# Attention and routed experts on one core: a reordered step, one root for a norm's factor, and a bias row rounded elsewhere

## What was changed

In the step k = 30 ScalarE rounds the probabilities ahead of the context of k - 2, and VectorE takes the low halves in the same order; so far only k = 31 had this order. The second square is now the product under the common root, (var + eps) * eps + var, with no division by the first square; its power -0.5 is the whole factor, and what was the product of the two roots is gone. The deviation that undoes the factor is square times root, one linked product more in `way_back`. The bias row of the values is rounded whole by ScalarE, and VectorE only subtracts. One drain of turned weights (n = 10) on ScalarE goes behind the last gate's exponential and the load of the square root's table.

```diff
--- before.py
+++ after.py
@@ -146,12 +146,10 @@
         mv = sb("mv", [P, BLOCK_TILES, 2])
         squares = sb("squares", [P, 2, BLOCK_TILES, 1])
         roots = sb("roots", [P, 2, BLOCK_TILES, 1])
-        rvar = sb("rvar", [P, BLOCK_TILES, 1])
-        inner = sb("inner", [P, BLOCK_TILES, 1])
+        deviation2 = sb("deviation2", [P, BLOCK_TILES, 1])
         minus_half = sb("minus_half", [P, 2, BLOCK_TILES, 1])
         ones32 = sb("ones32", [P, P])
         gate = sb("gate", [P, BLOCK_TILES, 1])
-        both = sb("both", [P, BLOCK_TILES, 1])
         pay = sb("pay", [P, BLOCK_TILES, ROW])
         pay_last = sb("pay_last", [P, BLOCK_TILES, ROW])
         yT = sb("yT", [P, 2, BLOCK])
@@ -230,6 +228,7 @@
         wq_split = sem("wq_split")
         wk_split = sem("wk_split")
         wv_split = sem("wv_split")
+        bv_hi_ready = sem("bv_hi_ready")
         bv_split = sem("bv_split")
         wout_split = sem("wout_split")
         pool_step = sem("pool_step")
@@ -534,6 +533,9 @@
             act.wait_ge(small_turned, 1)
             act.copy(small[:, 0:2 * C], ps_ctx[:, 0, 0:2 * C]).then_inc(small_ready, 1)
             high_weights(2, 0)
+            act.wait_ge(bv_cleared, 1)
+            act.wait_ge(bv_loaded, 16)
+            act.copy(bv_parts[0:1, :], bv_row[:]).then_inc(bv_hi_ready, 1)
             act.wait_ge(small_ready, 1)
             tanh_qk(0)
             high_weights(0, 1)
@@ -553,11 +555,11 @@
                 exp_scores(k)
                 if k + 1 < GROUPS:
                     tanh_qk(k + 1)
-                if k == GROUPS - 1:
+                if k >= GROUPS - 2:
                     high_probs(k)
                 if k >= 2:
                     high_ctx(k - 2)
-                if k < GROUPS - 1:
+                if k < GROUPS - 2:
                     high_probs(k)
                 if s >= 1 and i == 6:
                     exp_gate(s - 1)
@@ -582,11 +584,11 @@
             high_ctx(GROUPS - 1)
             drain_turned(2)
             tanh_out(BLOCKS - 1)
-            for n in range(3, 11):
+            for n in range(3, 10):
                 drain_turned(n)
             exp_gate(BLOCKS - 1)
             act.activation(sd3[:, 0, :], eps[:], ACT.Sqrt)
-            for n in range(11, 16):
+            for n in range(10, 16):
                 drain_turned(n)
             act.wait_ge(table_ready, 1)
             first_rows = table_row(1, mybir.EngineType.Activation, SLOTS - P, RING)
@@ -641,7 +643,6 @@
             def split_bv(h):
 
                 cols = slice(h * HALF, (h + 1) * HALF)
-                link(dve.tensor_copy(bv_parts[0:1, cols], bv_row[:, cols]))
                 dve.tensor_tensor(bv_parts[32:33, cols], bv_row[:, cols], bv_parts[0:1, cols],
                                   ALU.subtract).then_inc(bv_split, 1)
 
@@ -710,10 +711,8 @@
                 link(last)
                 var = mv[:, :, 1:2]
                 link(dve.tensor_scalar(squares[:, 0], var, EPS, None, ALU.add))
-                dve.reciprocal(rvar[:], squares[:, 0])
-                link(dve.scalar_tensor_tensor(out=inner[:], in0=squares[:, 0], scalar=EPS, in1=var, op0=ALU.mult,
-                                              op1=ALU.add))
-                dve.tensor_tensor(squares[:, 1], inner[:], rvar[:], ALU.mult).then_inc(var_ready, 1)
+                dve.scalar_tensor_tensor(out=squares[:, 1], in0=squares[:, 0], scalar=EPS, in1=var, op0=ALU.mult,
+                                         op1=ALU.add).then_inc(var_ready, 1)
 
             def residual_beside(blk, h):
 
@@ -739,20 +738,20 @@
                 dve.wait_ge(rstd_ready, blk + 1)
 
                 wait(dve, scattered, 16 * BLOCK_TILES * blk)
-                link(dve.tensor_tensor(both[:], roots[:, 0], roots[:, 1], ALU.mult))
                 normed_rows(range(BLOCK_TILES))
                 way_back()
 
             def normed_rows(tiles, rows=pay):
 
                 for t in tiles:
-                    last = dve.tensor_scalar(rows[:, t, 0:D], y[:, t, :], mv[:, t, 0:1], both[:, t, :],
+                    last = dve.tensor_scalar(rows[:, t, 0:D], y[:, t, :], mv[:, t, 0:1], roots[:, 1, t, :],
                                              ALU.subtract, ALU.mult)
                 return last
 
             def way_back(rows=pay):
 
-                dve.scalar_tensor_tensor(out=rows[:, :, BACK:BACK + 1], in0=squares[:, 1], scalar=2.0, in1=roots[:, 1],
+                link(dve.tensor_tensor(deviation2[:], squares[:, 1], roots[:, 1], ALU.mult))
+                dve.scalar_tensor_tensor(out=rows[:, :, BACK:BACK + 1], in0=deviation2[:], scalar=2.0, in1=roots[:, 0],
                                          op0=ALU.mult, op1=ALU.mult)
 
             def centre_centroids():
@@ -832,10 +831,9 @@
             split_first_xT()
             low_weights(0, 0)
             low_weights(1, 0)
-            dve.wait_ge(bv_cleared, 1)
-            dve.wait_ge(bv_loaded, 16)
+            low_weights(2, 0)
+            dve.wait_ge(bv_hi_ready, 1)
             split_bv(0)
-            low_weights(2, 0)
             low_weights(0, 1)
             low_weights(1, 1)
             for m in value_units(-1):
@@ -865,11 +863,11 @@
                 if k >= 1:
                     normalise(k - 1)
                     drain_beside(k)
-                if 2 <= k < GROUPS - 1:
+                if 2 <= k < GROUPS - 2:
                     low_ctx(k - 2)
                 low_probs(k, 0)
                 low_probs(k, 1)
-                if k == GROUPS - 1:
+                if k >= GROUPS - 2:
                     low_ctx(k - 2)
                 for m in value_units(k):
                     if m < GROUPS:
```

## The computation

```python
def proj(W, bias):
    y = jnp.tanh(states @ W + bias)
    return y.reshape(b, s, h, d).transpose(0, 2, 1, 3)
q, k, v = (proj(Wq, bq), proj(Wk, bk), proj(Wv, bv))
alpha = jnp.einsum('bhqd,bhkd->bhqk', q, k) / jnp.sqrt(jnp.float32(d))
alpha = jax.nn.softmax(jnp.where(causal, alpha, lowest), axis=-1)
ctx = jnp.einsum('bhqk,bhkd->bhqd', alpha, v)
attn = jnp.tanh(ctx @ Wo + bo)
x = _layernorm(x + attn)                 # (x - m) / sqrt(v + 1e-5)

aff = x @ centroids.T
es = jnp.argmax(aff, axis=1)             # one expert for each token
gate = sigmoid(aff[es])
h = _layernorm(x, ln_g[e], ln_b[e])      # the second norm of the same row
ye = x + relu(h @ w1[e].T + b1[e]) @ w2[e].T + b2[e]
x = _layernorm(x + gate * ye + (1 - gate) * x)
```

## Where the time went without the edit

| | us |
|---|---|
| measured time, median of three | 299.96 |
| profiled execution, its own time | 300.31 |
| profiled execution, span in the trace | 298.3 |
| TensorE busy (matmuls) | 276.0 (93%) |
| TensorE weight loads | 232.4 (78%) |
| ScalarE busy | 228.6 (77%) |
| VectorE busy | 225.5 (76%) |
| GpSimd busy | 106.9 (36%) |

### Profiler output for the unedited kernel

How to read it: one execution, slowest core, us unless ns; L and a number is a source line. 1 busy time by engine, 2 the same in 40 slices (tenths; PEclk the granted TensorE clock), 3 DMA queues, 4 the chain that set the end, 5 groups by cost and what they waited for, 6 DMA issues and landing times.

```text
span 298.3 us, 7467 instructions
## 1 busy us (share of the span) xinstructions
PE 276.0 (93%) x2830; PEld 232.4 (78%) x2830; DVE 225.5 (76%) x573; ACT 228.6 (77%) x430; POOL 106.9 (36%) x141
## 2 busy tenths in 40 slices
PE   7989999999999999999999999998897779999960
PEld 7668778878878787888778878886686679999960
DVE  1889977766778997877899786788877706988970
ACT  4598888888798788879878888986866608888860
POOL 7025211323232422454342145434116410555552
PEclk9999999999999999999999999999999999999995
DMA  6859999990000000000000000000001056566500
GB/s 199 228 156 339 323 273 273 273 240 2 2 3 0 2 0 3 11 10 11 11 0 2 2 10 11 11 9 2 1 2 38 19 170 220 174 220 207 176 32 1
DMA packets 31719, 27.37 MB, mean 92 GB/s; under 512 B 1771, under 2 KB 25270, under 8 KB 31684
## 3 DMA queue, kind: packets, MB, share of 16 engines
q1 hardware_dynamic: 29828, 24.48, 29.7%
q0 software_dynamic: 1248, 2.14, 2.2%
q10 hardware_dynamic: 608, 0.28, 0.4%
HBM read 9.46 MB, written 11.78 MB: 71 GB/s over the span
## 4 chain that ended last, share of the span: by engine, by line
PE 80%; DVE 9%; ACT 4%; issue 3%; DMA 1%; POOL 1%; POOLq 0%; DVEq 0%; SPq 0%; ACTq 0%
PE ps_work L1010 9%; PE ps_scores L1064 8%; PE ps_work L1012 7%; PE ps_work L1011 7%; PE ps_scores L1267 6%; PE ps_scores L1058 6%; PE ps_work L1005 5%; PE ps_ctx L1093 4%; PE ps_ctx L1095 4%; PE ps_ctx L1094 4%; PE ps_scores L1278 3%; PE ps_proj L1278 3%; PE ps_work L1046 3%; PE ps_proj L1010 2%; PE ps_proj L1012 2%
## 5 line engine op out<-in xcount | busy, mean ns | idle before, releaser
L419 POOL TENSOR_SCALAR_AFFINE_SELECT probs<-probs 128x512 f32<-128x512 f32 x64 | 47.3, 762 | 128.0 <-ACT probs L498 127.9
L498 ACT ACTIVATE probs<-ps_scores,log_factor 128x1024 f32<-128x1024 f32 x64 | 54.3, 902 | 15.2 <-PE ps_scores L1058 15.0
L680 DVE TENSOR_TENSOR p_lo<-probs,p_hi 128x1024 f16<-128x1024 f32 x64 | 58.3, 951 | 3.7 <-ACT p_hi L505 3.6
L505 ACT CAST p_hi<-probs 128x1024 f16<-128x1024 f32 x64 | 50.3, 836 | 0.2 <-POOL probs L419 0.2
L1064 PE MATMUL ps_scores<-w2T 64*128 64x256 f32 x256 | 50.2, 389 | 0.0
L1058 PEld LDWEIGHTS ps_scores<-w2T 64*128 64x128 f32 x256 | 35.5, 186 | 13.1 <-issue 11.2
L1093 PEld LDWEIGHTS ps_ctx<-v_hi,p_hi 128*128 128x128 f16 x384 | 34.7, 98 | 11.6 <-issue 8.5
L483 ACT ACTIVATE w2T<-ps_work,small 128x512 f32<-128x512 f32 x64 | 40.7, 696 | 2.4 <-PE ps_work L1012 2.4
L1058 PE MATMUL ps_scores<-w2T 64*128 64x128 f32 x256 | 42.0, 284 | 0.0
L1093 PE MATMUL ps_ctx<-v_hi,p_hi 128*128 128x65 f16 x384 | 38.4, 195 | 2.7 <-DVE p_lo L680 1.3
L1094 PE MATMUL ps_ctx<-v_lo,p_hi 128*128 128x64 f16 x384 | 38.2, 193 | 0.0
(11 more groups left out here) (194 smaller groups left out, 643.7 us busy)
## 6 DMA issues: line engine op xcount, KB each, us to landing
slots<-fill SPq DMA_DIRECT2D x4, 2244.0 KB, 21.3
w1n<-wb SPq DMA_DIRECT2D x23, 259.0 KB
w2n<-in_L_ffn_w_dram SPq DMA_DIRECT2D x1, 2048.0 KB, 15.1
w2n<-slots SPq DMA_DIRECT2D x19, 66.0 KB, 2.2
x_all<-in_L_attn_states_dram SPq DMA_DIRECT2D x1, 768.0 KB, 9.1
wb<-in_L_attn_Wq_dram SPq DMA_DIRECT2D x2, 256.0 KB, 3.7
wb<-in_L_attn_Wk_dram SPq DMA_DIRECT2D x2, 256.0 KB, 4.1
wb<-in_L_attn_Wv_dram SPq DMA_DIRECT2D x2, 256.0 KB, 4.9
```

The source lines that it names most:

```text
L419: pool.affine_select(out=v, in_=v, compare_op=ALU.is_ge, fill=0.0, base=0, pattern=[[0, 4], [1, P]], channel_multiplier=-1).then_inc(probs ...
L498: act.activation(probs[:, g % 2, cols], ps[:, cols], ACT.Exp, scale=DH ** -0.5, bias=log_factor[:]).then_inc(exp_done, 1)
L505: act.copy(p_hi[:, g % 2, cols], probs[:, g % 2, cols]).then_inc(p_hi_ready, 1)
L680: dve.tensor_tensor(p_lo[:, g % 2, cols], probs[:, g % 2, cols], p_hi[:, g % 2, cols], ALU.subtract).then_inc(probs_ready, 1)
```

## Expected

TensorE was taken as busy nearly all the time, so only shortening its waits could show. Terms of 0.4 + 0.6 + 0.25 + 0.4 = 1.65 us, less a little for absorbed gains, gave 298.5 us, range 297.6 to 299.4 us.

## On the chip

The edit saved 0.83% of the run time.

The changed kernel takes 297.55 us (median of six runs, 296.95 to 298.02) against 299.96 us before (299.75 to 300.87): a ratio of 0.9917 with a 95% interval of 0.9902 to 0.9932, so 2.0 to 2.9 us less. The profiled execution took 297.83 us, with a span of 296.1 us where it was 298.3 us.

A forecast was written before the change was run, and what follows sets the result against it.

The forecast's parts named there:

- The norms of the three earlier blocks: Middle of the three earlier blocks, VectorE ahead of TensorE: the same 0.25 us saved in each, half counted, 0.4 us.
- The last block's norm and gate: Last norm: reciprocal and one dependent product go, shortening the chain to ScalarE's gate, scatters and expert loop by 0.25 us.
- The start: TensorE's first value product: casting the bias row on idle ScalarE shortens VectorE's chain ahead of it; 0.4 us reach TensorE.
- The feared case: Bias row lands late, ScalarE holds up the first tanh by over a microsecond, ending at 300.7 us; slower given 0.03.
- The last but one step: Step k = 30: two waits go, low half and contexts come 1.0 us earlier, 0.6 us survive the next step.
- The allowance: Whole kernel: a little taken off the 1.65 us sum for gains that later waits absorb, giving 298.5 us.

## Review

### Why the prediction was right in direction and too small

**The main cause of the measured 2.41 us is the norm with one root, taken four times.** With this part alone on the old kernel the time was 298.65 us against 300.27 us (ratio 0.9943, 0.9910 to 0.9977), and in its trace the lead (by how much an instruction starts earlier than in the kernel before) grew by 0.28, 0.26, 0.25 and 0.28 us at the four norms: 1.1 us. The other parts are worth 0.49 us (order of step 30), 0.46 us (bias row) and 0.10 us (moved drain) in the traces, and the four add up to 2.1 us, inside the measured 2.0 to 2.9 us. The whole change shows the same sum in its own trace: 0.46 us at the first group, 0.79 us by three norms and 0.49 us by the order make 1.74 us, and its lead at the last of the 32 groups is 1.73 us.

**The norms of the three earlier blocks: this step failed.** The prediction put VectorE ahead of TensorE there, which was right, but counted only half of 0.25 us for each block, without a reason. Nothing behind VectorE absorbed the rest. In the kernel before, VectorE works without idle time from the squares (201.40 us) over the context's low half (201.95 us) to the end of the low probabilities (204.36 us), and TensorE stands idle for 0.81 us until they are there. TensorE is 93% busy over the span, yet in that step VectorE is on the chain. With the norm alone, the stretch from the first square to the low half fell from 0.55 to 0.29 us, and the reciprocals of the groups 12, 20 and 28 came 0.26 us earlier on average, each on top of the last: 0.79 us where 0.4 us were counted.

The operations that went work on four numbers for each partition and still took 0.13 to 0.18 us each in the trace, where a subtraction of 512 numbers takes 0.68 us. The Trainium skill, in VectorE: DVE Perf Modes (section "The TRN2 errata — SBUF-src ops pay a fixed extra latency per instruction"), says that VectorE pays a fixed extra cost for each instruction that reads from SBUF, the core's working memory, and that the cost does not grow with the operand; the trace agrees, with 0.13 to 0.18 us for four numbers.

**The last block's norm and gate: right mechanism, too small.** The prediction gave 0.25 us. The norm gave 0.28 us. The drain of turned weights that was moved behind the gate's exponential was left out of the sum, and is worth 0.10 us: from the last group's reciprocal of context sums to the count of each expert's rows the changed kernel gained 0.38 us, and 0.28 us with the drain put back.

**The start: right, and a little small.** 0.4 us were forecast for the cast of the bias row on ScalarE. It ran at 7.20 us in idle time, the tanh started at 9.66 us as before, and with this part alone the lead was 0.45 us at the first group and 0.51 us at the first tile of the expert loop. The feared case, a bias row that lands late and holds up the tanh, did not come.

**The last but one step: right mechanism, a little too large.** Forecast: 1.0 us earlier, of which 0.6 us survive, as the scores of step 31 come no earlier. With the order alone the lead rose by 0.89 us at group 30 and was 0.49 us at group 31; ScalarE idles 1.10 us ahead of the last exponential instead.

**The allowance was a second mistake.** The terms added up to 1.65 us and would have given 298.3 us; some 0.2 us were then taken off for later waits that absorb gains. With a granted clock of 1.00 in the tail none did: the lead at the last group came through to the first tile of the loop. What took some of it, in one of two profiles of the changed kernel, was a fall of the clock, 0.21 us, and the prediction did not name that.

**What is left over is open.** Each trace holds three things that vary between executions of one kernel: how early TensorE's clock rises at the start (up to 0.2 us), whether it falls in the tail, and when the weight loads of the expert loop land (0.65 us between two executions of the changed kernel). In the pair of profiles the loop alone was 0.33 us shorter with the change (39.69 against 40.02 us), and 39.69 us was also its length with the norm alone and with the order alone. The 0.3 us between the 2.1 us of the parts and the median's 2.41 us are within these three and within the interval; which of them makes it up was not measured.

### What to carry to other kernels

A busy share of 93% doesn't say which engine is on the chain in a given step: look at the one wait that TensorE has there, and whether the engine behind it works without a gap. Where it did here, each instruction taken from it counted in full, small ones too, once for each block. Landmarks whose leads are compared one by one separated effects of 0.1 us, where the intervals of the timed runs were one to two microseconds wide; but the traces compared must have the same granted clock.

### What the runs showed of the hardware

**TensorE's clock falls after a short wait in some executions and not in others.** In two of the eight profiles the granted clock was 0.50 for a stretch of the tail, beginning at about 230 us and at 231 us, just after TensorE had waited 1.36 and 1.62 us for the choice of experts with sparse work around it. The same kernels in another execution had the same waits and a clock of 1.00. Twenty turned tiles took 4.05 us with the fall and 2.52 us without it. With the order alone the fall took back all of 0.49 us, as two drains of turned weights stood ahead of the gate. In the changed kernel only one did, and the fall cost 0.21 us at the first tile (the lead grew by 0.19 us from group 31, and by 0.40 us without the fall).

**The clock's rise at the start moves too.** The four transposes of the first tokens start at 5.29 or 5.30 us in each profile, and take longer in some. The rows are those of the kernel before and of the norm alone, which are the same program up to there:

```profile
5.30 1.06 PE L1018 MATMUL ps_proj<-ident,x_all 128*128 128x128 f32 x4
```

```profile
5.29 0.89 PE L1013 MATMUL ps_proj<-ident,x_all 128*128 128x128 f32 x4
```

The twelve equal products behind them took 2.08 and 1.60 us. The profile gives a granted clock of 1.00 for both from 5 to 6 us, so that this is the clock is read from the durations alone: equal products take longer, as the turned tiles do with the clock at 0.50. It gave the norm alone its 0.18 us before it had changed anything, as the first projection starts 0.18 us earlier (8.46 and 8.64 us). The Trainium skill, in TensorE: Matmul & The Clock Gate (section "What's actually happening"), calls the point of the rise variable from run to run, since the monitor behind the clock does not start anew with the kernel; the eight profiles agree, with 0.86 to 1.06 us for the same four transposes, and both of these figures from the kernel with the order alone.
